# Gated scan: the drive stays in PSUM, the feed is made in halves, GpSimd copies the carry, and the reciprocal is split in four operations

### What does this kernel compute?

```python
h = _group_norm(x, gn_w, gn_b)
gate = sigmoid(einsum('oc,bchw->bohw', gate_w, h) + gate_b)
u = einsum('oc,bchw->bohw', upd_w, h) + upd_b
# step: s = g * s + (1 - g) * u
hw = _gated_scan(gate, u)       # along w
hh = _gated_scan(gate, hw)      # along h, fed with hw
return x + hh
```

### Which lines change?

The drive is written back into the update's PSUM bank, and the row scans read it there, two after each pair of drives' blocks. The third and fourth update matmuls wait for the row scans of the bank instead of for the drive. The feed product runs in two halves of four rows, each after its row scans. GpSimd copies the carry into `feed` ahead of it. The reciprocal's parts are made by two casts and two `scalar_tensor_tensor` with constants `less` prepared once; they stand between drives and row scans.

```diff
+def reciprocal_parts(eng, k, rstd, high, rest, middle, parts, less, part_step, rstd_done, count):
+    eng.wait_ge(part_step, k * count + 1)
+    eng.tensor_copy(high[:, :], rstd[:, :]).then_inc(part_step, 1)
+    yield
+    eng.wait_ge(part_step, k * count + 2)
+    eng.scalar_tensor_tensor(rest[:, :], high[:, :], less[:, 0:1], rstd[:, :], ALU.mult, ALU.add).then_inc(part_step, 1)
+    yield
+    eng.wait_ge(part_step, k * count + 3)
+    eng.tensor_copy(middle[:, :], rest[:, :]).then_inc(part_step, 1)
+    yield
+    eng.wait_ge(part_step, k * count + 4)
+    eng.scalar_tensor_tensor(parts[:, :], middle[:, :], less[:, 1:2], rest[:, :], ALU.mult, ALU.add).then_inc(rstd_done, 1)
+    yield
...
 # TensorE, front
                         pe.matmul(ps_gate[b % 2][:, :], w_fold[:, 0, :], cols(x_in[s], b), start=True,
                                   stop=True).then_inc(gate_mm, 1)
-                        pe.wait_ge(driven, k * BLKS + (b + 1))
+                        pe.wait_ge(scanned, k * BLKS + (b + 1))
                         pe.matmul(ps_upd[b % 2][:, :], w_fold[:, 1, :], cols(x_in[s], b), start=True,
...
 # GpSimd, front
-                    pool.wait_ge(scanned, k + 2)
+                    pool.wait_ge(fold_step, a * 3 + 3)
                     pool.wait_ge(down_done, k + 2)
-                    pool.tensor_tensor(by_row(feed), rows(keep[s][:, :]), rows(across[:, :]), ALU.mult).then_inc(fed, 1)
+                    pool.sem_inc(carry_seen, 1)
+                    pool.tensor_copy(feed[:, :, 0], down[1 - s][:, :, ROWS])
+                    for h in range(2):
+                        some = slice(h * (ROWS // 2), (h + 1) * (ROWS // 2))
+                        pool.wait_ge(scanned, k * BLKS + (2 * h + 4))
+                        pool.tensor_tensor(by_row(feed)[:, some, :], rows(keep[s][:, :])[:, some, :],
+                                           rows(across[:, :])[:, some, :], ALU.mult).then_inc(fed, 1)
...
 # VectorE, once
+                dve.tensor_scalar(less[:, 0:1], part_mask[:, 0:1], -1.0, None, ALU.add)
+                dve.tensor_scalar(less[:, 1:2], part_mask[:, 2:3], -1.0, None, ALU.mult).then_inc(made, 1)
...
 # VectorE, front
+                    parts_of = recip_parts(k - 2) if former else iter(())
                     for b in range(BLKS):
                         dve.wait_ge(upd_mm, k * BLKS + (b + 2))
                         dve.wait_ge(gates_done, k * BLKS + (b + 3))
-                        if b == 0:
-                            dve.wait_ge(scanned, k + 1)
-                        dve.scalar_tensor_tensor(cols(drive, b), ps_upd[b % 2][:, :], bias[:, 1:2], cols(keep[s], b),
-                                                 ALU.add, ALU.mult).then_inc(driven, 1)
-                        if former:
-                            reciprocals(b, k - 2)
-                    dve.wait_ge(driven, k * BLKS + (BLKS + 2))
-                    dve.wait_ge(fed, k + 2)
-                    for r in range(ROWS):
-                        ins = dve.tensor_tensor_scan(row(across, r), gate[s][:, :, r + 1], row(drive, r), 0.0,
-                                                     ALU.mult, ALU.add)
-                    ins.then_inc(scanned, 1)
+                        dve.scalar_tensor_tensor(ps_upd[b % 2][:, :], ps_upd[b % 2][:, :], bias[:, 1:2],
+                                                 cols(keep[s], b), ALU.add, ALU.mult).then_inc(driven, 1)
+                        if former and b == 0:
+                            reciprocal(k - 2)
+                        next(parts_of, None)
+                        if b % 2:
+                            for c in (b - 1, b):
+                                dve.wait_ge(driven, k * BLKS + (c + 3))
+                                if c == 0:
+                                    dve.wait_ge(fed, k * 2 + 4)
+                                for i in range(per_blk):
+                                    r = c * per_blk + i
+                                    ins = dve.tensor_tensor_scan(row(across, r), gate[s][:, :, r + 1],
+                                                                 ps_upd[c % 2][:, i * S:(i + 1) * S], 0.0,
+                                                                 ALU.mult, ALU.add)
+                                ins.then_inc(scanned, 1)
+                                next(parts_of, None)
 
                 def height_scan(a, n, s, k, ks):
                     dve.wait_ge(down_done, k + 2)
-                    dve.tensor_copy(feed[:, :, 0], down[1 - s][:, :, ROWS]).then_inc(carried, 1)
-                    dve.wait_ge(carried, k + 1)
-                    dve.wait_ge(fed, k + 3)
+                    dve.wait_ge(fed, k * 2 + 6)
```

More of the change, by code:

```diff
@@ L219, in gated_scan_layer @@
         keep = [m.sb(f"sc_keep{s}", [P, SPAN]) for s in range(2)]
-        drive = m.sb("sc_drive", [P, SPAN])
+        rest = m.sb("sc_rest", [P, P])
+        less = m.sb("sc_less", [P, 2])
         across = m.sb("sc_across", [P, SPAN])
@@ L256, in gated_scan_layer @@
         driven, scanned, fed = m.sem("sc_driven"), m.sem("sc_scanned"), m.sem("sc_fed")
-        carried, down_done, y_done = m.sem("sc_carried"), m.sem("sc_down_done"), m.sem("sc_y_done")
+        carry_seen, down_done, y_done = m.sem("sc_carry_seen"), m.sem("sc_down_done"), m.sem("sc_y_done")
         center_mm, squared = m.sem("sc_center_mm"), m.sem("sc_squared")
@@ L334, in _ @@
                 pe.wait_ge(consts, n_consts)
-                pe.wait_ge(made, 4)
+                pe.wait_ge(made, 5)
                 pe.sem_inc(center_mm, BLKS + 1)
@@ L397, in front @@
                     act.wait_ge(down_done, k + 1)
-                    act.wait_ge(fed, k + 1)
+                    act.wait_ge(fed, k * 2 + 2)
                     for b in range(BLKS):
@@ L432, in _ @@
             def _(pool):
-                pool.sem_inc(fed, 2)
+                pool.sem_inc(fed, 4)
                 pool.sem_inc(y_done, 4)
@@ L458, in _ @@
                 dve.sem_inc(driven, 2)
+                dve.sem_inc(scanned, 2)
                 dve.sem_inc(normed, 2)
                 dve.sem_inc(down_done, 2)
-                for signal in (rstd_done, scanned, fold_step):
+                for signal in (rstd_done, fold_step):
                     dve.sem_inc(signal, 1)
@@ L486, in start_pair, with reciprocal, recip_parts @@
                     dve.tensor_scalar(neg_bias[:, :], bias[:, 0:1], -1.0, None, ALU.mult).then_inc(bias_ready, 1)
[L488 to L493, removed]
+                def reciprocal(k):
+                    dve.wait_ge(std_done, k + 2)
+                    dve.wait_ge(spread_mm, k * BLKS + 1)
+                    dve.reciprocal(rstd[:, :], std[:, :]).then_inc(part_step, 1)
+                def recip_parts(k):
+                    yield from reciprocal_parts(dve, k, rstd, high, rest, middle_part, parts, less, part_step,
+                                                rstd_done, 4)
                 def front(a, n, s, k, ks, former=True):
+                    parts_of = recip_parts(k - 2) if former else iter(())
                     for b in range(BLKS):
@@ L541, in _ @@
                     for s in range(2):
-                        for step in range(4):
-                            reciprocals(step, k0 + NCH - 2 + s)
+                        reciprocal(k0 + NCH - 2 + s)
+                        for _ in recip_parts(k0 + NCH - 2 + s):
+                            pass
                         back(a, NCH - 2 + s, s, k0 + NCH - 2 + s, a * half + half - 1)
```

### What does the profiler show before the change?

The page is one execution under the profiler, slowest core; times in us unless marked ns, Lnnn a source line. Parts: engine busy times, 40 slices in busy tenths (PEclk is TensorE's granted clock), DMA queues, the critical chain, the costliest instruction groups (busy, mean ns, idle before and its releaser), DMA issues. The chain is left out here.

```text
span 23179.5 us, 306876 instructions
## 1 busy us (share of the span) xinstructions
PE 18594.6 (80%) x97878; PEld 14523.6 (63%) x97878; DVE 16314.2 (70%) x14764; ACT 11104.8 (48%) x12668; POOL 13920.3 (60%) x7436
## 2 busy tenths in 40 slices
PE   1766667888887888887788878788888879998998
PEld 0333336777776777777777777777777769994333
DVE  7999993444447888888888888888888872224444
ACT  1666664555553444444444444444444442226776
POOL 0444441111117999999999999999999980002222
PEclk9888888999998888888888888888888879999999
DMA  6333333333331000000000000000000005554444
GB/s 259 135 130 129 130 136 83 81 79 76 81 79 31 23 26 26 24 25 26 26 23 26 26 24 24 26 26 23 26 26 23 26 22 150 149 151 181 181 184 170
DMA packets 985471, 1789.73 MB, mean 77 GB/s; under 512 B 47889, under 2 KB 835985, under 8 KB 878674
## 3 DMA queue, kind: packets, MB, share of 16 engines
q1 hardware_dynamic: 528722, 1114.86, 15.0%
q10 hardware_dynamic: 456704, 674.29, 9.6%
HBM read 972.48 MB, written 816.48 MB: 77 GB/s over the span
## 5 line engine op out<-in xcount | busy, mean ns | idle before, releaser
L982 PE MATMUL df_ps_conv<-df_plane,df_conv_w 128*128 (+1 forms) x19200 | 4202.7, 381 | 2062.1 <-ACT df_hidden L1023 2007.7
L1035 ACT ACTIVATE df_terms<-df_ps_logit 128x1530 f32<-128x1530 f32 x1600 | 2314.6, 1447 | 6622.4 <-POOL df_sums L1098 6193.6
L982 PEld LDWEIGHTS df_ps_conv<-df_plane,df_conv_w 128*128 128x128 f32 x19200 | 3809.2, 239 | 2251.9 <-issue 2245.1
L993 PEld LDWEIGHTS df_ps_logit<-df_hidden,df_filter_w 65*128 65x128 f32 x28800 | 4427.4, 195 | 339.0 <-issue 150.9
L993 PE MATMUL df_ps_logit<-df_hidden,df_filter_w 65*128 (+1 forms) x28800 | 4542.4, 313 | 3.3 <-ACT df_hidden L1029 3.3
L1126 DVE TENSOR_REDUCE df_largest<-df_ps_logit 128x170 bf16<-128x1530 f32 x1600 | 2792.6, 1745 | 1704.3 <-PE df_ps_logit L993 1698.2
L1093 POOL TENSOR_TENSOR df_partial<-df_partial 128x680 f32<-128x680 f32 x1600 | 3574.8, 2234 | 203.4 <-DVE df_partial L1143 83.9
L1139 DVE TENSOR_TENSOR df_terms<-df_terms,df_plane 128x1530 f32<-128x1530 f32 x1600 | 3446.8, 2154 | 180.8 <-ACT df_terms L1035 176.0
L1090 POOL TENSOR_TENSOR df_partial<-df_terms 128x680 f32<-128x680 f32 x1600 | 3231.7, 2020 | 50.9 <-ACT df_terms L1035 50.9
L1426 POOL TENSOR_TENSOR ff_x<-ff_y,ff_x 128x512 f32<-128x512 f32 x512 | 645.2, 1271 | 3390.8 <-DMA ff_x<-image_scratch 1853.9
L1143 DVE TENSOR_TENSOR df_partial<-df_terms 128x680 f32<-128x680 f32 x1600 | 2621.8, 1639 | 55.1
(11 more groups left out here) (175 smaller groups left out, 29786.1 us busy)
## 6 DMA issues: line engine op xcount, KB each, us to landing
df_plane<-polar_scratch SPq DMA_DIRECT2D x320, 491.0 KB, 5.7
filtered_scratch<-df_turned SPq DMA_DIRECT2D x320, 425.0 KB, 4.7
st_x<-in_x SPq DMA_DIRECT2D x64, 2048.0 KB, 7.4
sc_x<-in_x SPq DMA_DIRECT2D x128, 1024.0 KB, 4.7
y_scratch<-sc_y ACTq DMA_DIRECT2D x128, 1024.0 KB, 3.9
xn_scratch<-sc_xn ACTq DMA_DIRECT2D x128, 1024.0 KB, 3.9
fs_x<-xn_scratch SPq DMA_DIRECT2D x256, 512.0 KB, 4.6
image_scratch<-is_image ACTq DMA_DIRECT2D x256, 512.0 KB, 3.5
```

The costliest lines, as they stand in the source:

```text
L982: ins = pe.matmul(ps_conv[:, 0:TILE], conv_w[:, shift // 4, shift % 4, :, :], plane[:, bass.ds(window, TILE, 2)], start=(shift == 0), stop ...
L993: ins = pe.matmul(ps_logit[t][:, tap // 3, tap % 3 * TILE:tap % 3 * TILE + TILE], filter_w[:, tap, :], hidden[:, bass.ds(n % 2 * CHUNK + a ...
L1035: act.activation(terms[t][:, 0, :, :].rearrange("p (b c) q -> p b (c q)", b=3), logits(t), ACT.Exp).then_inc(exped, 1)
```

### How long did it take before?

| | |
|---|---|
| time, median of 3 | 23178.94 us (23178.89 to 23179.11) |
| span of the profiled execution | 23179.5 us |
| first and last feed product of the scan stage | 465.1 and 3484.5 us, 128 of them |
| VectorE busy over the span | 16314.2 us (70%) |
| TensorE matmuls busy over the span | 18594.6 us (80%) |
| GpSimd busy over the span | 13920.3 us (60%) |
| ScalarE busy over the span | 11104.8 us (48%) |

### What was predicted before the run?

VectorE was taken to bound the scan stage, 23.3 us per chunk; 22.7 us with TensorE fast and 23.4 starting slow, weighted, saved about 0.5 us per chunk, some 65 us, giving 23110 us, range 22900 to 23270.

### Faster or slower?

New time over old: 1.0026, so close to no change.

The changed kernel takes 23243.16 us (median of 11 runs, 23230.24 to 23258.81), the kernel before 23180.08 us beside it: ratio 1.0026, 95% interval 1.0017 to 1.0034. It is slower by some 63 us; 23110 us had been forecast.

The account below looks back on a forecast made before the run.

Parts of the forecast that it names:

- The carry copy and the wait for the feed go: VectorE, scan stage: the carry copy (2.4 us) goes and the height scan follows the normalising products directly, about 2.6 us out.
- The subtraction's successor waits as long as the subtraction did: VectorE, line 195: the successor still reads two SBUF tensors while GpSimd reads SBUF, so no gain from the 2.7 us.
- Two operations fewer save about 0.5 us: VectorE, each chunk of the scan stage: the two operations dropped give about 0.5 us.
- 1.5 to 3 us come back through TensorE: Third update waits for row scans, fourth gate behind it; with products 0.3 to 0.7 us later, 1.5 to 3 us return.
- slow start: TensorE after long idle starts at half speed: update alone 2.07 us instead of 1.13, release to gate activations about 5 us.
- TensorE stays fast in some chunks: Scan stage: chunks with TensorE fast take 22.7 us, slow starts 23.4; weighted, about 0.5 us per chunk goes.
- the other side: Strongest way to a slower kernel: slow TensorE in every chunk and delayed gates, 23270 us; slower had chance 0.19.
- The sum: Per chunk of the scan stage: 22.7 us with TensorE fast, 23.4 starting slow, against 23.3; 21.5 if the successor does not wait.
- The delayed gates hold up the next chunk's first drive: Between chunks: the late gates also delay the next chunk's first drive, 0.7 us more per chunk.

### Why was the prediction wrong?

The main cause: keeping the drive in its PSUM bank makes the third and fourth update matmuls wait for row scans. TensorE then stands idle for 5.24 us in a chunk, restarts at half speed, and the third and fourth drives and the normalising products wait for what it makes. With the drive alone put back into SBUF, and the rest of the change left in, the kernel took 22924.79 us against the change's 23243.16: the bank cost 318 us net, as the row scans out of SBUF were themselves 1.35 us slower in the chunk shown, and all the rest of the change brought 261 us against the 23185.39 us of the kernel before on that chip.

Point by point, in one chunk of each kernel. These lines of the kernel before give the sizes of what was to go (start, duration, engine, line, in brackets the idle time before):

```profile
1499.24 2.84 DVE L195 TENSOR_TENSOR sc_rstd<-sc_rstd,sc_high 128x128 f32<-128x128 f32 x1
...
1509.14 2.45 DVE L525 TENSOR_TENSOR sc_xn<-sc_centered,sc_ps_spread 128x512 f32<-128x512 f32 x4
1511.52 2.61 DVE L514 COPY sc_feed<-sc_down 128x256 f32<-128x256 f32 x1
1514.34 4.96 DVE L518 TENSOR_TENSOR_SCAN sc_down<-sc_gate,sc_feed 128x2304 f32<-128x2304 f32 x1 [0.22 <-DVE sc_feed L514]
```

- *The carry copy and the wait for the feed go, about 2.6 us per chunk.* Right. From the end of the normalising products to the height scan the kernel before spent 2.8 us, in the copy and a short wait; in the change the height scan follows the products at once.
- *The subtraction's successor waits as long as the subtraction did.* Right. The subtraction is line 195 of the kernel before; its successor, the fused operation that makes `rest`, took 2.29 us in the chunk of the change, until GpSimd's sum of x and the scan's result was over. It ended 5.97 us behind the end of the height scan; before, the subtraction ended 6.08 us behind it. The Trainium skill, "SBUF — State Buffer", section "Who interferes with whom", says that a VectorE instruction with two SBUF inputs contends with a GpSimd instruction that reads SBUF. The trace agrees: in 124 of the 128 chunks the fused operation ended 0.15 us behind GpSimd's sum (2.289 us in the median of all), and in the four in which GpSimd did nothing beside it, it took 0.35 us.
- *Two operations fewer save about 0.5 us.* Right in size: drives and parts behind that wait, idle time left out, took 2.4 us before and about 1.9 us now. The count was wrong, as seven steps behind the reciprocal became four.
- *1.5 to 3 us come back through TensorE.* This step failed, by its size: 4.05 us came back, 0.72 before the third drive (for the third update), 2.52 before the fourth drive (for the fourth gate's `keep`) and 0.81 before the normalising products (for the spread deviations). The chain from the release of the third update to the end of `keep` was set at 3.7 us, or about 5 us with a slow start, against 2.5 us of work of VectorE; it measured 5.44 us (1517.28 to 1522.72). So the slow values for the fourth drive (2.5 us) and the products (0.7 us) were about right, and the wait of the third drive, 0.72 us, was put at nothing.
- *TensorE stays fast in some chunks.* This weighting failed with it. The slow start was named, and priced into the other side at 23270 us, but taken for one case of two, and a slower kernel got a chance of 0.19. In the change it is the rule: the third update started at half speed in 124 of 128 chunks. The kernel before had such starts too, in 35 chunks, but VectorE waited for an update matmul 8 times there and 133 times in the change (21.8 and 110.8 us). The prediction took its price from the beginning of a pair of images and left open how often it would be paid.
- *The sum: 22.7 us per chunk where TensorE stays fast, 23.4 where it starts slow.* These do not follow from the terms. From 23.3 us, less 2.6 and 0.5, plus 1.5 to 3, come 21.7 to 23.2 us; the prediction names nothing for the 1.0 and 0.2 us on top. Its terms alone would have forecast a time still farther below the measured one, so that it came as near as it did is in part luck.
- *The delayed gates hold up the next chunk's first drive.* They do, by 0.81 us in the chunk of the change, but it costs nothing: the cast and the fused operation behind it last until GpSimd's sum ends in any case. So the 23270 us of the other side came near the measured 23243.16 us with only one of its two reasons, the slow start in every chunk.

So 3.3 us saved (2.8 + 0.5) and 4.05 us lost: 0.75 us longer for this part of the chunk; from the end of the subtraction or its successor to the height scan the traces have 12.26 us before and 12.99 us after.

How much of the loss is the clock: with five matmuls of no use per chunk put into TensorE's idle time, and nothing else touched, the kernel took 23036.95 us, so 206 of the 318 us went. The third update then started at half speed in 4 chunks of 128. The 206 us are the gain from the faster restart less whatever the added matmuls cost, which was not measured apart. The Trainium skill, "TensorE: Matmul & The Clock Gate", section "HAM oscillation — how this bites in real kernels", describes a kernel whose TensorE goes back to the low clock in the wait of every tile and starts the next tile cold each time. The trace of the change agrees for the wait of 5.24 us, with a granted clock of 0.51 between 1517 and 1521 us; behind the wait of 1.80 us earlier in the same chunk the third gate ran at full speed, in 1.12 us. Issuing the third and fourth gates ahead of the updates brought next to nothing by itself (23229.09 us): the wait moved from the gate, 2.52 us, to the first normalising product, 2.37 us. With the gates ahead and four unused matmuls the scan stage of the profiled execution, on another chip, was 47 us shorter than with the five added matmuls alone, and 61.6 us longer than with the drive in SBUF. That rest fits the held bank itself: the fourth update, and the centring and squares behind it, cannot start before the second pair of row scans. No run shows this apart.

Left open: whether the four-operation reciprocal, the carry on GpSimd or the halves of the feed brought most of the 261 us; they were not run one by one.

### What carries over to other kernels?

A consumer that works in place in a PSUM bank lengthens the time for which the producer is shut out; count what stands behind the producer in its queue, not only the next product. Where a change makes a wait of several microseconds for TensorE in each step of a loop, price the restart at the duration that the trace shows at half speed (2.07 us here instead of 1.13), in every step, and ask which engine waits for it: the same slow start cost little in the kernel before, where VectorE had other work. When busy time falls by hundreds of microseconds and the time does not, list the idle gaps of one step in order: their sum was the answer here.

### What did the runs show that was not expected?

The idle time right before a matmul does not tell its speed. With the third and fourth gates issued ahead of the updates, the third gate came 1.80 us behind the last matmul and ran at full speed; the fourth came 0.41 us behind that and took 1.84 us, at a granted clock of 0.52 between 1506 and 1510 us:

```profile
1504.34 1.12 PE L370 MATMUL sc_ps_gate<-sc_x,sc_w_fold 128*128 128x512 f32 x2 [1.80 <-ACT sc_keep L430]
...
1505.87 1.84 PE L370 MATMUL sc_ps_gate<-sc_x,sc_w_fold 128*128 128x512 f32 x2 [0.41 <-ACT sc_keep L430]
```

With the added matmuls as well, the same fourth gate came 0.40 us behind the third and took 1.13 us. And in the kernel before the third update took 1.13 us behind 2.00 us of idle time in one chunk and 2.08 us behind 2.02 us in another.

More work made the kernel faster: with five added matmuls per chunk TensorE was busy for 318 us of 400 instead of 257 (1500 to 1900 us), the granted clock rose from 0.86 to 0.99, and the kernel came out 206 us shorter. The clock of a whole stage says less: it was 0.87 in the kernel before, 0.86 in the slower change and 0.85 with the drive put back into SBUF, the fastest of all. What counted was whether VectorE waited for the matmuls that ran at half speed.
